# Two of four shared-expert units moved into the first expert layer's index arithmetic

## The diff under test

`SHARED` falls from four to two: stage f0 keeps the shared units of groups 2 and 3, and those of groups 0 and 1 run inside stage g0. TensorE gets a program for g0 of its own: two hidden blocks ahead of the prefix products, four behind them, the down product of group 0, two more hidden blocks, the inverse, and the down product of group 1. ScalarE runs the eight Silus, with the gates' Exp between the second and the third. VectorE makes the eight products in four places of its chain (two each), adds the result of group 0 before it reads the inverse, and that of group 1 in f0. The early units use PSUM banks 3 to 6 for the hidden blocks and 7 and 6 for the results, and lie in `wb`, the tile into which the weights of f1 are loaded; that load now waits for the second result, and the store of the normalized rows goes ahead of it. TensorE no longer waits for the slots at the entry of f0, but before its third hidden block. The hidden banks of f0 are turned by two places. Left out of the diff below are a second slot for `warm` (a one-column activation that loads a table) and the calls of `g0_pe` and `early_act` for the stage g0 on TensorE and ScalarE.

```diff
--- before.py
+++ after.py
@@ -42,7 +42,8 @@
 
 
 PLACES = {"f3": (4, 8)}
-SHARED = 4
+NEARLY = 2
+SHARED = NG - NEARLY
 UNITS = {"f0": SHARED + 7, "f1": E}
 XE_DEEP, YS_DEEP = 3, 2
 NBLK = 40
@@ -141,7 +142,9 @@
                    **{name: NT for name in ("sc_ps", "sm_in", "ex_ready", "pt_ps", "pt_ready", "av_ps", "av_read")},
                    dve=2 * NG + 2 * NT)),
     ("r0", 1, dict(**_ROUTER, normal_ready=NG, dve=12)),
-    ("g0", 1, dict(exp_in=1, exp_ready=1, cum_in=1, cum_ps=1, hot_ready=4, inv_ps=1, slot_ready=1, dve=36)),
+    ("g0", 1, dict(exp_in=1, exp_ready=1, cum_in=1, cum_ps=1, hot_ready=4, inv_ps=1, slot_ready=1, dve=36,
+                   early_h1=FB * NEARLY, early_h=FB * NEARLY, early_act=FB * NEARLY, early_mid=FB * NEARLY,
+                   early_y=NEARLY, early_read=NEARLY)),
     ("f0", 1, _units("f0")),
     ("m3", 1, dict(tri_ready=3, len_in=1, len_ps=1, len_ready=1, dve=8)),
     ("a1", NG // 2, dict(gathered0=32, gathered1=32, wide_ready=1, **_times(2, dict(combined=1, **_times(4, _NORM), **_times(3, _TURN),
@@ -980,13 +983,25 @@
             eng.tensor_copy(A3.rearrange("p (k c) -> p k c", k=2), A2[:, :, 0:128]).then_inc(sem["cum_in"], 1)
             eng.tensor_tensor(GATE[:, 2, :], VL[:, :, 1], VL[:, :, 0], ALU.subtract).then_inc(sem["exp_in"], 1)
             eng.tensor_copy(etab[:, 0, 0:24], const("experts"))
+            early_product_dve(eng, 0)
+            early_product_dve(eng, 1)
             eng.wait_ge(sem["cum_ps"], count(st, "cum_ps", 0, 1))
             places_dve(eng, link, 2 * NT)
             kept = T3[:, 256:512]
             link(eng.tensor_scalar(kept, T2[:, 0:256], float(CAP0), None, ALU.is_le))
+            early_product_dve(eng, 2)
+            early_product_dve(eng, 3)
             gates_dve(eng, link, st)
             slots_dve(eng, link, const("place"), kept)
-            inverse_dve(eng, link, st)
+            early_product_dve(eng, 4)
+            early_product_dve(eng, 5)
+
+            def beside(eng):
+                early_product_dve(eng, 6)
+                early_product_dve(eng, 7)
+                early_result_dve(eng, 0)
+
+            inverse_dve(eng, link, st, beside)
             link.end()
 
         def g3_dve(eng, link):
@@ -1278,6 +1293,75 @@
         YS = carve(232, YS_DEEP, 3 * D)
         ROWS_OF = {"f0": CAP0, "f1": CAP1}
 
+        def group_columns(g):
+            return XALL[:, g * GW:(g + 1) * GW]
+
+        EMID = wb[:, 0:NEARLY * FB * GW].rearrange("p (u f c) -> p u f c", u=NEARLY, f=FB)
+        ESIDE = wb[:, NEARLY * FB * GW:(NEARLY * FB + 2) * GW].rearrange("p (n c) -> p n c", n=2)
+        EY_BANK = (7, 6)
+
+        def ec(name, k):
+            return count("g0", name, 0, k)
+
+        def early_up_pe(eng, c):
+            u, f = divmod(c, FB)
+            pair = 5 - 2 * (c % 2)
+            if c == 0:
+                eng.wait_ge(sem["x_ready"], total("a0", "x_ready"))
+            if c == 1:
+                eng.wait_ge(sem["lg_ready"], total("r0", "lg_ready"))
+            if c >= 2:
+                eng.wait_ge(sem["early_mid"], ec("early_mid", c - 1))
+            eng.matmul(ps[:, pair, :], W1[:, E - 1, f * P:(f + 1) * P], group_columns(u), start=True, stop=True)\
+               .then_inc(sem["early_h1"], 1)
+            eng.matmul(ps[:, pair + 1, :], W3[:, E - 1, f * P:(f + 1) * P], group_columns(u), start=True, stop=True)\
+               .then_inc(sem["early_h"], 1)
+
+        def early_down_pe(eng, u):
+            eng.wait_ge(sem["early_mid"], ec("early_mid", FB * (u + 1)))
+            for j in range(GT):
+                for f in range(FB):
+                    last = eng.matmul(ps[:, EY_BANK[u], j * P:(j + 1) * P], EMID[:, u, f, j * P:(j + 1) * P],
+                                      W2[:, E - 1, f, :], start=(f == 0), stop=(f == FB - 1))
+            last.then_inc(sem["early_y"], 1)
+
+        def early_result_dve(eng, u):
+            x = group(xs, u)
+            eng.wait_ge(sem["early_y"], ec("early_y", u + 1))
+            eng.tensor_tensor(x, x, quad(ps[:, EY_BANK[u], :]), ALU.add).then_inc(sem["early_read"], 1)
+
+        def early_act(eng):
+            eng.wait_ge(s_zero, 16 * 2)
+            warm(eng, ACT.Silu)
+            for c in range(FB * NEARLY):
+                if c == 2:
+                    exp_gate(eng, "g0")
+                    warm(eng, ACT.Silu, 26)
+                eng.wait_ge(sem["early_h1"], ec("early_h1", c + 1))
+                if c >= 2:
+                    eng.wait_ge(sem["early_mid"], ec("early_mid", c - 1))
+                eng.activation(ESIDE[:, c % 2, :], ps[:, 5 - 2 * (c % 2), :], ACT.Silu).then_inc(sem["early_act"], 1)
+
+        def early_product_dve(eng, c):
+            u, f = divmod(c, FB)
+            eng.wait_ge(sem["early_act"], ec("early_act", c + 1))
+            eng.wait_ge(sem["early_h"], ec("early_h", c + 1))
+            eng.tensor_tensor(EMID[:, u, f, :], ESIDE[:, c % 2, :], ps[:, 6 - 2 * (c % 2), :], ALU.mult)\
+               .then_inc(sem["early_mid"], 1)
+
+        def g0_pe(eng):
+            wait_loads(eng, "f0")
+            early_up_pe(eng, 0)
+            early_up_pe(eng, 1)
+            cum_pe(eng, "g0", 1, A3)
+            for c in range(2, 6):
+                early_up_pe(eng, c)
+            early_down_pe(eng, 0)
+            early_up_pe(eng, 6)
+            early_up_pe(eng, 7)
+            inverse_pe(eng, "g0")
+            early_down_pe(eng, 1)
+
         def units(st, layer, w1, w3, w2, b1):
 
 
@@ -1293,10 +1377,10 @@
                 return E - 1 if u < shared else u - shared
 
             def columns(u):
-                return XALL[:, u * GW:(u + 1) * GW] if u < shared else XTS[:, (u - shared) % 2, 0:width(u)]
+                return group_columns(u + NEARLY) if u < shared else XTS[:, (u - shared) % 2, 0:width(u)]
 
             def hidden_bank(c):
-                return 2 * (c % deep) if gated else c % deep
+                return 2 * ((c + 2) % deep) if gated else c % deep
 
             def pool(eng):
                 def fetch(r):
@@ -1325,6 +1409,8 @@
                 def turn(r):
                     eng.wait_ge(sem[f"xe{r % XE_DEEP}"], count(st, f"xe{r % XE_DEEP}", 0, 48 * (r // XE_DEEP + 1)))
                     eng.wait_ge(sem["xt_ready"], count(st, "xt_ready", 0, r))
+                    if gated and r == 0:
+                        eng.wait_ge(sem["early_read"], total("g0", "early_read"))
                     for n in range(3):
                         last = eng.transpose(ps[:, 6, n * P:(n + 1) * P], XE[:, r % XE_DEEP, n, :], ident)
                     last.then_inc(sem["xt_ps"], 1)
@@ -1337,6 +1423,8 @@
                         c = FB * u + f
                         if c >= deep:
                             eng.wait_ge(sem["mid_ready"], count(st, "mid_ready", 0, c - deep + 1))
+                        if gated and c == 2:
+                            eng.wait_ge(sem["slot_ready"], total("g0", "slot_ready"))
                         b = hidden_bank(c)
                         last = eng.matmul(ps[:, b, 0:n], w1[:, e, f * P:(f + 1) * P], columns(u), start=True, stop=True)
                         if gated:
@@ -1348,6 +1436,8 @@
                 def down(u):
                     n, e = width(u), expert(u)
                     eng.wait_ge(sem["y_read"], count(st, "y_read", 0, u))
+                    if gated and u == 0:
+                        eng.wait_ge(sem["early_read"], ec("early_read", 1))
                     eng.wait_ge(sem["mid_ready"], count(st, "mid_ready", 0, FB * (u + 1)))
                     for j in range(-(-n // P)):
                         m = min(P, n - j * P)
@@ -1417,7 +1507,7 @@
                 def result(u):
                     eng.wait_ge(sem["y_ps"], count(st, "y_ps", 0, u + 1))
                     if u < shared:
-                        x = xs[:, GT * u:GT * u + GT, :]
+                        x = group(xs, u + NEARLY)
                         eng.tensor_tensor(x, x, quad(ps[:, 7, :]), ALU.add).then_inc(sem["y_read"], 1)
                         return
                     r = u - shared
@@ -1433,6 +1523,7 @@
 
                 if gated:
                     product(0)
+                    early_result_dve(eng, 1)
                 for u in range(units_):
                     if gated and u + 1 < units_:
                         product(u + 1)
@@ -2448,8 +2539,9 @@
             load("a1")
             eng.wait_ge(s_zero, 16 * 2)
             eng.wait_ge(sem["x_ready"], total("a0", "x_ready"))
+            rows_out_sp(eng, 0)
+            eng.wait_ge(sem["early_read"], total("g0", "early_read"))
             load("f1")
-            rows_out_sp(eng, 0)
             rows_back_sp(eng, "a1", 0, (0, 1))
             load("f2")
             rows_back_sp(eng, "a1", 0, (2, 3))
@@ -2484,7 +2576,7 @@
                 wait_loads(eng, *needs.get(st, []))
                 if st == "a1":
                     eng.wait_ge(sem["tri_ready"], total("m3", "tri_ready"))
-                if st in ("f0", "f1", "f3"):
```

(13 more changed lines are left out.)

## What the kernel has to compute

```python
def _L0_ffn_ref(x, ln_g, ln_b, Wr, W1, W3, W2, W1s, W3s, W2s):
    # T = 1024 (for the capacity), E_ROUTED = 7, TOP_K = 2, hidden width 512
    h = _layernorm(x, ln_g, ln_b).reshape(Tn, D)
    logits = h @ Wr
    top_vals, top_idx = jax.lax.top_k(logits, TOP_K)
    gates = jax.nn.softmax(top_vals, axis=-1)
    idx = top_idx.T.reshape(-1)
    onehot = jax.nn.one_hot(idx, E_ROUTED, dtype=jnp.int32)
    pos = jnp.sum(jnp.cumsum(onehot, axis=0) * onehot, axis=-1) - 1
    keep = pos < CAPACITY                       # 366 rows for each routed expert
    xe = jnp.zeros((E_ROUTED, CAPACITY, D), h.dtype).at[idx, pos_c].set(h[tok], mode='drop')
    a = jnp.einsum('ecd,edf->ecf', xe, W1)
    b = jnp.einsum('ecd,edf->ecf', xe, W3)
    ye = jnp.einsum('ecf,efd->ecd', jax.nn.silu(a) * b, W2)
    ...
    shared = jax.nn.silu(h @ W1s) * (h @ W3s) @ W2s      # every token
    out = routed + SHARED_SCALE * shared
```

## Baseline

| what | value |
|---|---|
| time before, median of 3 runs | 1195.41 us (1193.07 to 1198.77) |
| the profiled execution's own time | 1195.72 us |
| its span in the profile | 1193.8 us |
| TensorE matmuls (PE) busy | 815.7 us, 68% |
| VectorE (DVE) busy | 679.3 us, 57% |
| ScalarE (ACT) busy | 394.8 us, 33% |
| GpSimd (POOL) busy | 374.3 us, 31% |
| granted TensorE clock, mean of the span | 0.779 of full |

### One profiled run, no edit

The page is one execution under the profiler, slowest core; times in us unless marked ns, Lnnn a source line. Parts: engine busy times, 40 slices in busy tenths (PEclk is TensorE's granted clock), DMA queues, the critical chain, the costliest instruction groups (busy, mean ns, idle before and its releaser), DMA issues.

```text
span 1193.8 us, 16494 instructions
## 1 busy us (share of the span) xinstructions
PE 815.7 (68%) x5317; PEld 587.0 (49%) x5318; DVE 679.3 (57%) x2109; ACT 394.8 (33%) x791; POOL 374.3 (31%) x407
## 2 busy tenths in 40 slices
PE   4899529994573643755823449999889886439782
PEld 2677525663452432644622336665444443428772
DVE  3675473334776775781038854555597877453223
ACT  2453402221211121002311322223687785316551
POOL 3000103163111124005741200081894400127883
PEclk9899559998575575556975559999699999559997
DMA  8800520012300002001144000000000000101114
GB/s 249 262 3 2 142 53 20 8 43 76 89 1 1 0 1 61 1 1 31 45 151 99 0 1 1 1 1 9 4 7 9 9 1 1 35 16 43 45 45 118
DMA packets 80534, 50.22 MB, mean 42 GB/s; under 512 B 24308, under 2 KB 72428, under 8 KB 80458
## 3 DMA queue, kind: packets, MB, share of 16 engines
q1 hardware_dynamic: 75018, 39.15, 12.1%
q0 software_dynamic: 5440, 10.13, 3.3%
HBM read 35.79 MB, written 13.50 MB: 41 GB/s over the span
## 4 chain that ended last, share of the span: by engine, by line
PE 27%; issue 10%; DVE 8%; ACT 7%; POOL 4%; DMA 2%; DVEq 0%; SPq 0%; POOLq 0%
ACT work L2186 5%; PE ps L2121 4%; PE ps L1179 3%; PE ps L1155 3%; PE ps L1157 3%; PE ps L1469 2%; PE ps L2095 2%; PE ps L1491 2%; PE ps L2108 1%; DMA work<-xtok,slots 1%; PE ps L746 1%; ACT cs L2190 1%; PE ps L1341 1%; POOL work L1548 1%; POOL ytok L1559 1%
## 5 line engine op out<-in xcount | busy, mean ns | idle before, releaser
L1306 POOL DMA_INDIRECT work<-xtok,slots x45 | 45.8, 1018 | 141.0 <-issue 76.2
L2186 ACT ACTIVATE work<-ps 128x1024 f32<-128x1024 f32 (+1 forms) x96 | 82.6, 881 | 8.3 <-PE ps L2095 7.0
L367 POOL TENSOR_TENSOR work<-work,con 128x4 f32<-128x4 f32 x24 | 25.4, 1056 | 181.5 <-DVE work L356 181.5
L373 PE MATMUL ps<-con,work 128*128 128x128 f32 x64 | 16.8, 414 | 86.2 <-DVE work L361 76.3
L1936 DVE TENSOR_SCALAR work<-work 128x1024 f32<-128x1024 f32 (+1 forms) x64 | 52.6, 829 | 21.0 <-ACT work L2186 19.7
L2095 PE MATMUL ps<-ax 49*128 49x512 bf16 (+3 forms) x256 | 51.9, 316 | 15.7 <-ACT work L2186 14.5
L779 POOL TENSOR_TENSOR work<-work,con 128x4 f32<-128x4 f32 x16 | 16.5, 1032 | 146.9 <-DVE work L800 89.1
L378 ACT ACTIVATE work<-ps 128x512 f32<-128x512 f32 x16 | 9.6, 597 | 152.0 <-PE ps L373 152.0
L1313 POOL DMA_INDIRECT ytok<-work,slots x45 | 44.9, 997 | 47.2 <-DVE work L1427 29.0
L1548 POOL DMA_INDIRECT work<-xtok,slots x40 | 41.8, 1044 | 50.2 <-DVE slots L941 38.4
L1469 PE MATMUL ps<-work 128*128 128x128 f32 x320 | 48.0, 297 | 12.2 <-issue 9.7
(11 more groups left out here) (392 smaller groups left out, 2230.4 us busy)
## 6 DMA issues: line engine op xcount, KB each, us to landing
wb<-in_L_ffn_W SPq DMA_DIRECT2D x2, 2048.0 KB, 9.4
wb<-in_L_ffn_W SPq DMA_DIRECT2D x16, 256.0 KB, 6.2
hT<-ytok SPq DMA_DIRECT2D x16, 256.0 KB, 4.6
wa<-in_L_ffn_W SPq DMA_DIRECT2D x2, 1792.0 KB, 14.3
xtok<-hT SPq DMA_DIRECT2D x3, 1024.0 KB, 5.1
ytok<-wb SPq DMA_DIRECT2D x1, 2560.0 KB, 17.4
work<-ytok SPq DMA_DIRECT2D x8, 256.0 KB, 5.0
wa<-in_L_ffn_W SPq DMA_DIRECT2D x7, 256.0 KB, 5.6
```

The lines of the kernel that those rows point to most:

```text
L1306: eng.indirect_dma_start(XE[:, r % XE_DEEP, n, :], None, xtok, row_index(0, 3 * r + n), bounds_check=B * S, oob_is_err=False)\
L2186: eng.activation(hat_places(kind, T, e), gap_banks(kind, e), ACT.Abs).then_inc(sem["gap_read"], 1)
```

## On the chip

The edit saved 1.4% of the run time.

The kernel took 1180.01 us (median of 4 runs, 1175.52 to 1181.67) against 1196.01 us before (1193.07 to 1198.77): a ratio of 0.9861, 95% interval 0.9824 to 0.9897. The profiled execution took 1181.67 us, its span is 1179.9 us. That is 16 us less by the medians and 13.9 us less by the two spans.

What follows compares the result with a forecast made beforehand. Bound first by VectorE's index arithmetic, then TensorE. Two units leaving save 20.9 us; entry 8.5 us later (3.5 + 1.5 + 3.5) leaves about 12.5 us gain. Predicted 1182.5 us, range 1176 to 1191 us.

Steps and rivals of the forecast that it cites:

- the entry of TensorE into the expert stage: Start of the expert stage: TensorE enters near 187 us instead of 178.25, about 8.5 us later.
- Two units of 10.4 us leave the later stretch: Stretch of shared units behind the slots: two fewer units, 2 x 10.4 = 20.9 us less TensorE work.
- the cold start: Full clock comes only after 3 us of dense matmuls; some of this loss may be saved too, no size given.
- VectorE's added work: Index chain ahead of the slots: eight products and one result, 6.2 us, about 2.8 hidden in waits, slots 3.5 us later.
- The 1.5 us added for prefix matmuls: Index chain: estimated 1.5 us for prefix matmuls behind two hidden blocks and third and fourth products possibly awaiting half-clock TensorE.
- The second unit's down product behind the inverse: Before TensorE enters the expert stage: 3.5 us, perhaps more if the clock fell again while the inverse ran.
- The gathers: Behind the remaining two shared units: over 10 us of slack, even beside the moved load of the next experts' weights.
- The strongest way to the other side: Index stretch: clock stays at half, TensorE free only near 199 us, time about 1196 us; no chance of its own.

## Review

### Why the prediction was right, and which terms were off

The forecast was 1182.5 us, between 1176 and 1191, faster by over 0.5% with a chance of 0.87. The kernel took 1180.01 us, 16.0 us less than the 1196.01 us before (ratio 0.9861). From the 1195.41 us known at the forecast, its gain of 12.5 us gives 1182.9 us; the 1182.5 us are 0.4 us lower for no term that it names. The gain was forecast too small: a clock saving was left out, and the entry of TensorE into the expert stage was put too late. Inside that entry two errors cancelled by luck, as told below.

The main cause is the overlap: TensorE, which stood idle while VectorE did the index arithmetic, now does two of the four shared units there. With the units, tiles and banks of the change, but these units started only behind the slots, the time went back to 1197.7 us (1196.38 before, ratio 1.0006, interval 0.9989 to 1.0022). No gain of the moved load of the next weights, of the earlier store of the rows or of the turned PSUM banks is seen there: from the first routed transpose to the end its trace is within 0.3 us of the kernel before, though its load is issued at 211.56 us and not, as with the change, at 193.70 us. A share of the gain is the clock, 1.5 us, and it too comes from the early work (below).

The account, from the traces, with events counted from the copy of the logits: from the first hidden block of the expert stage to the first routed transpose it was 39.7 us with four shared units and is 17.3 us with two, 22.4 us less. (A routed unit works on the rows of one expert; its transpose comes right behind the shared units.) That stage begins 6.1 us later (32.6 us behind the logits instead of 26.5). Net 16.3 us, and nothing of it is given back up to the load of the rows for the next stage: from the transpose to there it is 72.6 us in both. From that stage's first transpose to the end it is 891.5 us against 890.0, within what seven traces spread over (889.1 to 891.5).

Point by point:

- Two units of 10.4 us leave the later stretch, 20.9 us. This held. The other 1.5 us of the 22.4 is the cold start, the time lost while the stage's first blocks run at half clock, which the forecast only said may be saved. It was saved in full: the stage's first blocks now run at a granted clock of 0.98 to 1.00, where before they began at 0.50 to 0.56. With the early units left out altogether, the granted clock at the entry was 0.50 again. The half clock at the entry lasted about 3 us in the trace before and about 5 us in that of the units started behind the slots, so the saving is no fixed amount.
- VectorE's added work: eight products and one result at 0.69 us, 6.2 us, of which 2.8 us was to hide in waits, leaving 3.5 us. The slots came 3.0 us later, counted from the logits. With the products cut to one column, and every wait kept, they came at 26.3 us, as before (26.2): it is the products' own time that delays them, not waiting. In pairs they take 1.28 us, 0.64 us each. The forecast's 3.5 us for this term fits: from the first copy of the sums to the inverse the chain became 2.6 us longer, and there, before the inverse is read, another 0.9 us. The 3.0 us are these 3.5 us less the 0.5 us that the next point gives back.
- The 1.5 us added for prefix matmuls that queue behind two hidden blocks, and for a third and fourth product that wait on a half clock: this step failed. The two blocks ahead brought TensorE to full clock some 4 us after they began, so the prefix products (2.07 us before) took 1.02 us, and VectorE's first copy of the sums came 6.6 us behind the logits instead of 7.1. The third product followed on the instruction before it without a wait. The forecast had the slots 5 us late; they were 3 us late.
- The second unit's down product behind the inverse: put at 3.5 us, "perhaps more if the clock fell again". It took 5.47 us, as the clock did fall to 0.50, from about 181 us on, after 5 us in which TensorE had only the thin inverse matmuls (busy 1.30 of 3 us from 175 to 178 us). When these gaps were filled with products that nobody reads, the granted clock stayed at 1.00, the down product took 3.84 us and the stage began 2.0 us earlier.
- The entry of TensorE into the stage: forecast 8.5 us later, near 187 us; measured 6.1 us later counted from the logits (at 185.25 us, in a trace whose logits were 0.9 us later). The slots' delay was put 2 us too high. The down product took longer than forecast, but it starts at 179.95 us, 1.9 us ahead of the slots, and so runs partly beside the end of the index chain, which the sum had left out. The product's 2.0 us of extra length and these 1.9 us nearly cancel, which is luck: the term of 3.5 us came out at 3.1 us of added delay.
- The gathers: no wait for them was forecast and there is none. The first routed transpose follows on a down product without a gap, though the load of the next weights is under way at that time (293 GB/s from 195 to 200 us).
- The strongest way to the other side, a clock at half through the whole index stretch with 1196 us, did not happen: full clock was granted from about 157 to 181 us.

The sum, 12.5 us, was thus short by the 1.5 us of cold start and by 2.4 us at the entry, which makes 16.4 us.

The Trainium skill, in "TensorE: Matmul & The Clock Gate", section "What's actually happening", says that "the default state is throttled, and activity releases the throttle". The trace agrees: 0.53 of full from 154 to 157 us and 1.00 from 157 on, once dense blocks of 512 columns had begun at 152.4 us. The same page's section "HAM oscillation — how this bites in real kernels" tells how a wait between stretches of compute makes the next one start slow. The run with the filled gaps shows this here, with waits of 0.5 to 0.7 us around the four bursts of the inverse: the down product behind them takes 5.47 us, and 3.84 us when they are filled.

Of the products, the Trainium skill in "VectorE: DVE Perf Modes", section "Why PSUM operands drop a tier", says that a PSUM operand holds float32 to the 1x rate. An estimate from the row for VectorE in the table of that page's section "The TRN2 errata — SBUF-src ops pay a fixed extra latency per instruction", (120 + 512) cycles at 0.96 GHz, is 0.66 us. The trace has 0.69 us for one alone and 0.64 us each in pairs, within 5% of it.

How much each early unit is worth: with one only, the transpose came 12.1 us ahead of the kernel before, and with both 16.3 us. The second unit's 10.4 us in the later stage buys only 4.2 us, since it brings four more products onto the chain and its down product behind the inverse. By the times alone (1180.74 us with one, 1180.01 us with both, four runs each) the two kernels cannot be told apart, so its worth is shown by one trace of each and not by times.

### What to carry to other kernels

While one engine works through a chain of small dependent instructions, dense work of an idle engine can run beside it for a fraction of its price: here two units that cost 20.3 us behind the chain cost 4.0 us beside it by the traces (6.8 us by the medians), as a kernel without them shows. Most of that price is the part that the chain's own engine must add (3.0 us of delay here), so count those instructions first, and test them by cutting them to one column with their waits kept. Measure from the last event that both kernels share, as the stretches ahead may differ by some microseconds from run to run.

### What the runs showed that was not expected

- TensorE's clock outlived its work: with one early unit the granted clock was still 1.00 from 166 to 169 us, in which TensorE did nothing, and 0.52 over the next 3 us.
- Adding matmuls made a stretch shorter: four products of 256 columns that nobody reads took the next down product from 5.47 to 3.84 us.
- The same instructions ahead of the changed stretch differ by up to 4.3 us from one execution to the next (logits at 148.27 to 152.61 us), with a granted clock of 1.00 from 40 to 50 us in the three early ones and 0.67 to 0.79 in the four late ones. This is as large as the effect of the second early unit.
